# Attention features kept on two partition ranges, with the score matmuls shared between them

**Trace summary.** How to read it: one execution, slowest core, us unless ns; L and a number is a source line. 1 busy time by engine, 2 the same in 40 slices (tenths; PEclk the granted TensorE clock), 3 DMA queues, 4 the chain that set the end, 5 groups by cost and what they waited for, 6 DMA issues and landing times.

```text
span 853.8 us, 17883 instructions
## 1 busy us (share of the span) xinstructions
PE 677.7 (79%) x5275; PEld 427.6 (50%) x5276; DVE 517.4 (61%) x1970; ACT 433.0 (51%) x860; POOL 277.3 (32%) x326
## 2 busy tenths in 40 slices
PE   2846306996989989989989989989884799799980
PEld 0312104664665655655666666656553466455550
DVE  5655205554776777678667767756835597344445
ACT  5855004674666665766756746756631144233330
POOL 4223100252242242422512512512200067255553
PEclk9987656998999999999999999989965899899995
DMA  2899981046111011111110110111044276122216
GB/s 49 101 112 112 108 90 35 29 106 125 33 38 55 31 43 49 37 43 43 41 63 22 41 58 22 41 49 46 25 123 135 75 224 170 46 61 62 61 32 197
DMA packets 74418, 60.48 MB, mean 71 GB/s; under 512 B 13160, under 2 KB 66538, under 8 KB 74381
## 3 DMA queue, kind: packets, MB, share of 16 engines
q1 hardware_dynamic: 71036, 52.63, 29.2%
q0 software_dynamic: 3344, 7.39, 3.4%
HBM read 23.25 MB, written 14.72 MB: 44 GB/s over the span
## 4 chain that ended last, share of the span: by engine, by line
PE 48%; DVE 15%; DMA 13%; issue 10%; POOL 5%; ACT 5%; SPq 2%; DVEq 0%; ACTq 0%; POOLq 0%
PE turned_bank L1325 14%; DMA bias<-later 8%; PE score_bank L1309 7%; PE turned_bank L1498 6%; PE y_bank L1341 5%; POOL sorted_rows L673 4%; PE turned_bank L1328 4%; DVE later L921 3%; DMA bias<-biased 2%; DVE biased L959 2%; PE misc L1360 2%; PE misc L1290 2%; ACT probs L704 2%; SPq L417 2%; DVE later L1023 1%
## 5 line engine op out<-in xcount | busy, mean ns | idle before, releaser
L959 DVE CUSTOM_DVE_ANT_0 biased<-score_bank,bias 128x512 f32<-128x512 f32 (+3 forms) x512 | 227.7, 485 | 122.8 <-PE score_bank L1309 97.4
L704 ACT ACTIVATE probs<-turned_bank 128x512 f32<-128x512 f32 (+1 forms) x384 | 182.5, 524 | 112.7 <-PE turned_bank L1325 112.7
L1325 PE MATMUL turned_bank<-ident,biased 128*128 128x128 f32 x1280 | 234.1, 295 | 4.9 <-ACT biased L711 4.9
L1325 PEld LDWEIGHTS turned_bank<-ident,biased 128*128 128x128 f32 x1280 | 164.4, 148 | 43.6 <-issue 20.1
L1328 PE MATMUL turned_bank<-neg_ident,rowmax 128*128 128x128 bf16 x768 | 157.2, 227 | 0.0
L1309 PE MATMUL score_bank<-kf,qf 48*128 48x512 bf16 (+3 forms) x512 | 100.4, 309 | 63.3 <-DVE last_max L959 30.7
L711 ACT ACTIVATE biased<-biased,neg_max 128x512 f32<-128x512 f32 x128 | 92.5, 723 | 70.7 <-DVE neg_max L967 70.7
L1309 PEld LDWEIGHTS score_bank<-kf,qf 48*128 48x128 bf16 x512 | 38.9, 96 | 138.3 <-issue 45.2
L1498 PE MATMUL turned_bank<-bias 128*128 (+1 forms) x160 | 89.1, 639 | 9.9 <-issue 5.9
L625 POOL TENSOR_TENSOR rstd<-var_eps,neg_half 128x4 f32<-128x4 f32 x16 | 16.3, 1020 | 232.2 <-DVE var_eps L916 232.2
L1328 PEld LDWEIGHTS turned_bank<-neg_ident,rowmax 128*128 128x128 bf16 x768 | 87.8, 114 | 0.0
(11 more groups left out here) (191 smaller groups left out, 977.2 us busy)
## 6 DMA issues: line engine op xcount, KB each, us to landing
bias<-biased SPq DMA_DIRECT2D x11, 640.0 KB, 15.4
qf<-parts SPq DMA_DIRECT2D x192, 32.0 KB
kf<-parts SPq DMA_DIRECT2D x192, 32.0 KB
bias<-_L_ffn_gate_up_proj_dram SPq DMA_DIRECT2D x16, 256.0 KB
bias<-later SPq DMA_DIRECT2D x5, 640.0 KB, 15.7
sorted_rows<-empty_row POOLq DMA_DIRECT2D x1, 3096.0 KB, 22.6
bias<-sorted_rows SPq DMA_DIRECT2D x48, 64.5 KB
xt<-in_L_attn_x_dram SPq DMA_DIRECT2D x8, 256.0 KB, 3.0
```

Of the source, the lines that this page charges most:

```text
L704: act.activation(probs[:, c0:c0 + n], turned_bank[k][:, 0:n], ACT.Exp).then_inc(turned_free, 1)
L959: last = V.tensor_tensor_reduce(out=biased[:, s, OFF[i]:OFF[i] + n], in0=score_bank[k][:, c0:c0 + n], in1=bias_v[:, h, OFF[i]:OFF[i] + n], ...
L1325: last = mm(dst, biased[:, s, OFF[i] + j * P:OFF[i] + j * P + P], ident[:, :], is_transpose=True, start=True, stop=(i == NQ - 1))
```

**Timings so far.**

| what | value |
|---|---|
| time, median of 3 runs | 853.61 us (851.87 to 859.27) |
| the profiled execution's own time, and its span | 855.59 us, 853.8 us |
| TensorE matmul busy | 677.7 us (79%) |
| VectorE, ScalarE, GpSimd busy | 517.4, 433.0, 277.3 us |
| mean granted clock of TensorE | 0.905 |
| chain that ended last | PE 48%, DVE 15%, DMA 13%, issue 10%, SPq 2% |
| DMA packets | 74418, of them under 512 B 13160 |

**Computes.**

```python
h = _layernorm(x, axis=-1) * (1 + ca) + sa
qkv = h @ Wqkv + bqkv
q, k, v = jnp.split(qkv, 3, axis=-1)            # each to (B, 16, 512, 8)
att = jnp.einsum('bhqd,bhkd->bhqk', q, k) * scale + bias     # bias: causal, -inf above the diagonal
att = jax.nn.softmax(att, axis=-1)
y = jnp.einsum('bhqk,bhkd->bhqd', att, v)
x = x + ga * (y @ Wproj + bproj)
...                                              # layer norm, shared and routed FFN, second residual
```

**Change tried.** Each feature of q and k is stored twice: on partitions 0 to 47 and on 64 to 111. The lower q rows hold query blocks 0 to 2, the upper q rows only block 3; the k rows are complete in both. The score matmul of block 3 takes both its operands from the upper rows, the other three from the lower. The number of DMAs of `features` goes from 12 to 24 for each group of four heads, and the counts waited for follow it (`FEAT`).

```diff
-FEAT = 16 * len(TERMS_Q)
+FEAT = 2 * 16 * len(TERMS_Q)
+ROWS_B = P // 2
...
-        qf = sb("qf", [KR, 2, 4, T], bf16)
-        kf = sb("kf", [KR, 2, 4, T], bf16)
+        qf = sb("qf", [ROWS_B + KR, 2, 4, T], bf16)
+        kf = sb("kf", [ROWS_B + KR, 2, 4, T], bf16)
...
                     terms, dst = ((TERMS_Q, qf), (TERMS_K, kf))[mat]
-                    for t, part in enumerate(terms):
-                        sp.dma_start(dst[HD * t:HD * t + HD, s, :, :], parts[W * g:W * g + W, mat, part, :])\
-                          .then_inc(feat_ready[s][mat], 16)
+                    last_q = (NQ - 1) * P
+                    cols = ((slice(0, last_q), slice(last_q, T)), (slice(0, T), slice(0, T)))[mat]
+                    for half, c in enumerate(cols):
+                        for t, part in enumerate(terms):
+                            row = ROWS_B * half + HD * t
+                            sp.dma_start(dst[row:row + HD, s, :, c], parts[W * g:W * g + W, mat, part, c])\
+                              .then_inc(feat_ready[s][mat], 16)
...
                     n = P * (i + 1)
-                    last = mm(score_bank[k][:, c0:c0 + n], qf[:, g % 2, h % 4, i * P:i * P + P],
-                              kf[:, g % 2, h % 4, 0:n], start=True, stop=True)
+                    row = ROWS_B if i == NQ - 1 else 0
+                    last = mm(score_bank[k][:, c0:c0 + n], qf[row:row + KR, g % 2, h % 4, i * P:i * P + P],
+                              kf[row:row + KR, g % 2, h % 4, 0:n], start=True, stop=True)
```

**After the run.** The kernel now needs 10.7% more time.

The changed kernel takes 945.7 us, the median of four runs (943.92 to 948.12). The ratio to the runs of the kernel before is 1.1069, with a 95% interval of 1.101 to 1.1129. The profiled execution took 944.4 us, its span is 942.6 us (before: 853.8).

A forecast was written before the change was run, and what follows sets the result against it. SyncE's issue queue was taken to bound the attention: its last issue ends near 673 us instead of 602 (+71), less 5 of slack, plus some 2 for the first batch; 853.6 + 68 = 922 us, range 898 to 942.

The forecast's parts named there:

- That the queue becomes the bound: Attention stage, SyncE's queue: 24 issues at 0.70 us make 16.8 us a group, more than the engines' 15.6 us.
- That an issue's price doesn't fall with its bytes: Feature DMAs on SyncE's queue: smaller ones cost the same; a 256 KB load issues in 0.43 us, a 32 KB one 0.67.
- The strongest rival: SyncE's feature issues: price follows bytes, a group takes about 12.6 us, queue stays hidden, some 835 us; chance of faster 0.04.
- That the matmuls may gain 0.33 us a head at most by running side by side: Score matmuls on TensorE: overlap hides at most the shorter one, 0.33 us a head; waits for features swallow any gain.
- The size: Whole kernel: 853.6 + 68 = 922 us, range 898 to 942; chance of slower 0.93.
- the sum of the queue's time: SyncE's queue from 144.1 us: 504 us for thirty groups plus 24.5 us, ending near 673 us instead of 602, +71.
- 3.5 us for each of seven batches: SyncE's queue at batch turns: loads, stores and the wait for a store to land add 24.5 us by estimate.
- the first batch's slow issues: First batch's stretch of 1.4 us issues on SyncE's queue: now weighs fully, some +2 us.
- The slack at the end: Last group of the attention: its earlier slack, some 5 us by estimate, comes off the +71, leaving +66.

**Why the time rose, and where the prediction was right and wrong.**

The main cause of the outcome is the count of DMA issues on SyncE's queue. Each feature DMA (it gathers rows of q or k for four heads) occupies the queue for 0.67 us, 0.70 to 0.71 us with the gap behind it, whether it carries 8, 24 or 32 KB. Twelve more for each group of four heads raise the queue's work from 8.4 to 17.1 us, while before the change the engines took 15.6 us for a group on average. The attention then goes at the pace of the queue: 73.4 us for a steady batch against 61.3 to 64.3. With all copies kept but made by 14 issues instead of 24, the kernel took 847.45 us; with the 24 issues kept and the matmuls undone, 946.68 us; the changed kernel takes 945.7.

- **That the queue becomes the bound: right.** The forecast held 16.8 us of issues for four heads against the 15.6 us that the engines take, and expected the attention to follow the queue. The chain of waits shows SyncE's queue at 36%, up from 2%. The Trainium skill, Perfetto Trace Analysis, section "What "DMA-bound" means", tells such a bound by an issuing engine's track that is solid with DMA slices; the trace agrees, the queue has no gap above 1 us in the 73.4 us of a batch except the 1.9 us behind a store. The same section has large descriptors as what matters there. Here the loss went when the issues went from 24 to 14 for a group, at more bytes moved. The version with 14 also moves a little more in each packet (818 against 744 bytes on average), but feature DMAs of 8, 24 and 32 KB cost the queue the same, so this kernel points to the count.
- **That an issue's price doesn't fall with its bytes: right.** It was taken from a 256 KB load of x that is issued in 0.43 us. The q issues of 8 and 24 KB have medians of 666 and 668 ns, the 32 KB ones before the change had 666. The strongest rival, a price that follows the bytes with a time of some 835 us, falls with this.
- **That the matmuls may gain 0.33 us a head at most by running side by side, and that the queue swallows it: right.** They do run side by side: the four score matmuls of a head took 0.71 us back to back before and take 0.50 us in about half of the cases, up to 0.21 us a head, and their busy time went from 100.4 to 84.6 us. The Trainium skill, TensorE: Matmul & The Clock Gate, section "The mechanism", states that matmuls on different row groups overlap; the trace agrees by the 0.71 and 0.50 us. With all 24 issues kept and the matmuls put back on one row range, the kernel took 946.68 us against 945.7, so the gain is indeed swallowed. With the split and without the further issues of the later groups the kernel took 850.71 us, a ratio of 0.9983 (0.9949 to 1.0017), so it isn't a gain that shows there; with the copies made by 14 issues a gain of 0.4% showed (0.9959, 0.9928 to 0.9989). Idle time ahead of the score matmuls took back 6.8 of the 17.1 us of busy time; where the rest went isn't shown.
- **The size: wrong, 922 us with a top of 942 against 945.7.** The step that failed is the sum of the queue's time: 30 groups of four heads at 16.8 us, 504 us, and 3.5 us for each of seven batches for loads, stores and a wait. It put the end of the last feature issue at 673 us, and 2 us for the first batch's slow issues were added behind it. The end was at 706.1 us, 33 later, and four terms account for that. First, the price of a group was 17.1 us and not 16.8, 9 us over thirty groups. Second, a steady batch added 73.4 - 4 x 17.1 = 5.0 us and not 3.5; over all seven, without the stall that comes fourth, it was some 34 us against 24.5, 9 more. Third, the queue's first feature issue of the attention stage began at 146.08 us instead of 144.10, 2 us, after a setup that has further issues too. Fourth, a stall cost 13 us where 2 had been allowed: GpSimd's queue writes 3 MB of zeros to memory behind its first batch, and with this fill moved behind the last batch, the queue's first four groups took 68.2 us instead of 72.8 and the batch after them 74.9 instead of 83.7. Whole times moved by 10 us, from 945.7 to 935.7.
- **Why the fill was missed.** The sum built the changed queue's time without the stall and took from it an end, 602 us, that has the kernel before's stall in it. Moving the fill took 9 us off the kernel before too by the ratio of the times (interval 4 to 15 us; 839.42 us with the fill moved), 6.5 us by its trace. So by the whole times most of the stall, and by the traces half of it, is no part of the gap between the kernels, but it stands in the measured end that the sum missed.
- **The slack at the end: off the other way.** The forecast took 5 us off for the slack of the last group. From the end of the last feature issue to the start of the last score matmul it was 23.2 us before and 12.4 us after, which gives back 10.8 us. From that matmul to the end of the span there were 228.6 us before and 224.1 after, 4.5 us less, for which no run gives the reason. The parts add up: 706.1 - 602.0 = 104.1, less 10.8 and 4.5, is 88.8 us, the difference of the spans.

**What to carry to other kernels.**

Count the issues of a queue, not its bytes, and hold their sum, at the price that the trace shows, against the time that the compute engines need for the same piece of work, including every load, store and wait that shares the queue. A queue at 54% (8.4 of 15.6 us) stands in no row of busy time and has no room to be doubled. Where data is needed twice, copy it once more in one large DMA over many partitions rather than repeat the many small ones. And when a new bound's time is summed from scratch and compared with a measured end, the stalls inside that measured end belong in the sum as well.

**What the runs showed of the hardware that had not been expected.**

- An issue's time on SyncE's queue followed neither bytes nor the count of rows in one direction: 0.40 to 0.43 us for 256 KB over 128 partitions, 0.59 us for 192 KB over 48 partitions, 0.66 us for the 48-partition copy of q's last block, 0.67 us for 8, 24 or 32 KB onto 8 partitions. What sets it wasn't isolated.
- While the 3 MB fill of GpSimd's queue ran, twelve issues on SyncE's queue took 11.10 and 10.37 us instead of 8.46, and TensorE's next scores started at 214.21 us, 14.7 us after the last of the k issues that they needed had ended. With the fill moved away the twelve took 8.46 us again, and six in the kernel before 4.21 us instead of 8.39. So a transfer on one queue lengthened the issues of another.
- With TensorE waiting on features its mean granted clock fell from 0.905 to 0.867 over the span (between 260 and 440 us it was 1.00 before and 0.83 to 0.96 after), and the mean fp32 transpose of the heads rose from 295 to 309 ns. In the steady batches the queue set the pace, so the attention shows no cost of it.
